# A decoder layer on eight cores: a new order for the steps of the last four row tiles

### What does this kernel compute?

```python
def reference(x, ctx, Wq, Wk, Wv, Wproj, lq1, lk1, lq2, lk2, W1, b1, W2, b2, gamma, beta, rhs):
    x = x + differential_attention(ln(x), ...) @ Wproj.T     # 16 causal maps of 32 columns, 8 heads of 64
    q = ln(x)                                                # cross attention, one head of 512
    a = softmax(q @ ctx.T / sqrt(512)) @ ctx
    z = ln(q + a) * gamma + beta
    f = relu(z @ W1.T + b1) @ W2.T + b2
    x = x + ln(f + z) * gamma + beta
    q8, s = int8_by_row(ln(x))                               # absmax / 127 of each row, rounded
    return x + (q8 @ int8_by_column(rhs)) * s * rhs_scale
```

### What does the change do?

Only the last four rows of the table WHEN differ, so the order of the steps of tiles 4 to 7 in each engine's list. Before, the four tiles went through each step together, a slot apart, several steps of different tiles in one slot. After, tiles 4 and 5 go through their steps first, tiles 6 and 7 follow some steps behind, and no two steps of TensorE share a slot. No instruction is added or taken away.

```diff
     (71, 73, 76, 79, 81, 85, 88, 90, 93, 96, 100, 103),
-    (105, 107, 109, 110, 111, 113, 116, 118, 121, 124, 127, 128),
-    (106, 108, 110, 111, 112, 114, 117, 119, 122, 125, 129, 130),
-    (107, 109, 111, 112, 113, 115, 118, 120, 123, 126, 129, 130),
-    (108, 110, 112, 113, 114, 116, 119, 121, 124, 127, 130, 131),
+    (105, 107, 110, 113, 117, 120, 124, 126, 128, 131, 136, 137),
+    (106, 108, 112, 115, 119, 123, 127, 129, 132, 134, 140, 142),
+    (109, 111, 118, 122, 130, 133, 138, 141, 144, 146, 150, 151),
+    (114, 116, 121, 125, 135, 139, 143, 145, 147, 149, 152, 153),
 ]
```

### Where does the old version spend its time?

How to read it: one execution, slowest core, us unless ns; L and a number is a source line. 1 busy time by engine, 2 the same in 40 slices (tenths; PEclk the granted TensorE clock), 3 DMA queues, 4 the chain that set the end, 5 groups by cost and what they waited for, 6 DMA issues and landing times.

```text
span 530.3 us, 6886 instructions; the slowest of 8 cores (522.5 to 530.3 us)
## 1 busy us (share of the span) xinstructions
PE 454.3 (86%) x2241; PEld 205.5 (39%) x2241; DVE 362.9 (68%) x638; ACT 203.9 (38%) x394; POOL 235.5 (44%) x283
## 2 busy tenths in 40 slices
PE   2889989879799998999889999999783998999633
PEld 1444444435344422344344434444231444455311
DVE  3569699868567665666645878796866643466894
ACT  3545332465566655445242253263230223112000
POOL 2226344526466667755435617445462410131133
PEclk9998878768778889999999999999995998999976
DMA  8667730582773313112020020200010200000001
GB/s 230 226 167 210 125 99 0 118 202 80 148 207 101 90 50 82 45 36 80 1 66 15 1 59 21 61 1 20 1 40 1 80 0 1 0 1 0 2 20 59
DMA packets 34179, 36.43 MB, mean 69 GB/s; under 512 B 5472, under 2 KB 23904, under 8 KB 34144
## 3 DMA queue, kind: packets, MB, share of 16 engines
q1 hardware_dynamic: 34144, 36.00, 25.8%
HBM read 29.69 MB, written 6.29 MB: 68 GB/s over the span
## 4 chain that ended last, share of the span: by engine, by line
PE 46%; DVE 19%; POOL 10%; issue 8%; DMA 7%; ACT 4%; SPq 3%; POOLq 0%; DVEq 0%; ACTq 0%
PE bank L693 9%; PE bank L705 8%; PE bank L721 8%; PE bank L633 7%; DMA shared<-in_ctx 5%; POOL attend_sb L977 5%; PE bank L619 3%; PE bank L549 2%; PE bank L684 2%; DVE small L1184 2%; POOL head_fac L1411 2%; POOL o_all L1399 1%; POOL o_all L1406 1%; PE bank L712 1%; DMA qk_scratch<-shared 1%
## 5 line engine op out<-in xcount | busy, mean ns | idle before, releaser
L852 ACT ACTIVATE attend_sb<-bank 128x512 f32<-128x512 f32 (+1 forms) x192 | 84.3, 491 | 103.5 <-PE bank L621 66.2
L977 POOL TENSOR_TENSOR attend_sb<-attend_sb 128x512 f32<-128x512 f32 (+3 forms) x80 | 83.4, 1043 | 51.2 <-ACT attend_sb L852 34.8
L633 PE MATMUL bank<-attend_sb,v_all 128*64 128x512 f32 (+3 forms) x384 | 90.7, 554 | 2.1 <-ACT attend_sb L858 1.1
L977 DVE TENSOR_TENSOR attend_sb<-attend_sb 128x512 f32<-128x512 f32 (+3 forms) x80 | 59.1, 739 | 18.7 <-ACT attend_sb L852 12.4
L619 PE MATMUL bank<-attend_sb 128*128 128x512 f16 (+1 forms) x192 | 57.7, 354 | 9.3 <-ACT attend_sb L852 4.4
L549 PE MATMUL bank<-shared 128*128 128x512 f16 x192 | 52.9, 443 | 3.0 <-DVE shared L1036 3.0
L1428 POOL TENSOR_TENSOR small<-small,eps 128x1 f32<-128x1 f32 x32 | 7.5, 234 | 93.3 <-DVE small L1186 93.3
L619 PEld LDWEIGHTS bank<-attend_sb 128*128 128x128 f16 x192 | 18.9, 101 | 46.0 <-ACT attend_sb L852 20.0
L549 PEld LDWEIGHTS bank<-shared 128*128 128x128 f16 x192 | 21.0, 110 | 31.6 <-issue 21.1
L705 PE MATMUL bank<-shared 128*128 128x512 f16 x144 | 32.1, 379 | 0.2 <-DVE shared L1178 0.2
L721 PE MATMUL bank<-shared 128*128 128x512 f16 x144 | 32.1, 379 | 0.0
(11 more groups left out here) (184 smaller groups left out, 833.2 us busy)
## 6 DMA issues: line engine op xcount, KB each, us to landing
attend_sb<-qk_scratch SPq DMA_DIRECT2D x160, 64.0 KB, 2.1
shared<-in_ctx SPq DMA_DIRECT2D x16, 256.0 KB, 6.0
qk_scratch<-shared SPq DMA_DIRECT2D x16, 256.0 KB, 3.7
shared<-in_x SPq DMA_DIRECT2D x14, 256.0 KB, 3.2
attend_sb<-in_L_xattn_W_t SPq DMA_DIRECT2D x4, 512.0 KB, 7.1
shared<-in_ctx_t SPq DMA_DIRECT2D x8, 256.0 KB, 6.7
out<-shared SPq DMA_DIRECT2D x6, 256.0 KB, 2.0
attend_sb<-in_L_attn_Wq_t SPq DMA_DIRECT2D x2, 512.0 KB, 5.9
```

The costliest lines, as they stand in the source:

```text
L633: last = pe.matmul(o_ps[m * VD:(m + 1) * VD, q0:CHUNK], v_all[:, j, h * VD:(h + 1) * VD], probs_of(p, j, m), start=(j == 0), stop=(j == ke ...
L852: act.activation(probs_of(p, j, m), s_ps(n)[:, span(p, j):CHUNK], ACT.Exp, scale=MAP_SCALE).then_inc(expd, 1)
L977: eng.tensor_tensor(acc, acc, probs_of(p, j, m), ALU.add).then_inc(added[m], 1)
```

### How fast was the old version?

| what | before |
|---|---|
| time, median of 3 runs | 535.9 us (534.7 to 545.24) |
| profiled execution, span of the slowest core | 530.3 us |
| spans of the eight cores | 522.5 to 530.3 us |
| PE (TensorE) busy | 454.3 us (86%) |
| DVE (VectorE) busy | 362.9 us (68%) |
| ACT (ScalarE) busy | 203.9 us (38%) |
| POOL (GpSimd) busy | 235.5 us (44%) |

### What happened to the run time?

New time over old: 1.0237, so slower.

| | before | after |
|---|---|---|
| time, median of 4 executions each | 535.44 us | 548.25 us |
| ratio after / before, 95% interval | | 1.0237 (1.0174 to 1.0300) |
| profiled execution, span of the slowest core | 530.3 us | 549.6 us |
| spans of the eight cores | 522.5 to 530.3 us | 538.8 to 549.6 us |
| PE busy | 454.3 us (86%) | 457.6 us (83%) |

A forecast was written before the change was run, and what follows sets the result against it. Tail bound by TensorE until about 497 us, then VectorE. Tile 6's W2 product would end at 499.5 us, 508.5 with gaps of 12 for 3; 27 more gives 535.5, 5 above before. Forecast 540.0 us, range 531.0 to 549.0.

The forecast's parts named there:

- the strongest rival: Over the whole tail: every gap also lowers the clock; with six such gaps and longer waits 549 us; slower 0.23.
- the likeliest class: Whole kernel's time within 2% of before, chance 0.69, beside faster 0.08 and slower 0.23.
- two ends behind the last W2 products are cheaper than four: After the last W2 products: VectorE takes 6.4 to 7.6 us per tile's end; two ends instead of four stand there.
- the forecast end: From tile 6's W2 product's end: 5.8 us held up, 4.4 product, some 9 tile 7's end, 7.9 last stretch: 27.
- gaps of 12 us in place of 3: TensorE before tile 6's W2 product ends: in-order VectorE list opens gaps of 3, 1, 2, 4 and 2 us.
- The low clock behind the new gaps: TensorE products behind gaps: slowed as the score product was, 6.74 us in place of 5.34; way to slower by over 2%.
- the work moved ahead: Before tile 6's W2 product ends: integer products of tiles 4 and 5 now come ahead of it, 2 us.

### Why was the prediction right in its direction and short in its size?

The prediction's claim was that the change gains nothing: it forecast 540.0 us, with 531 to 549 as the range, and the kernel took 548.25 us, 2.4% above before. That is inside the range only at its upper edge, which the strongest rival had set; the rise is some three times the forecast one (12.8 us against 4.1, or 5.2 by the prediction's sum), and the likeliest class, within 2% at 0.69, is one that the interval of 1.7 to 3.0% does not settle. The main cause of the loss: tiles 4 and 5 now finish beside the cross attention of tiles 6 and 7, and VectorE, which serves its list in order, is full there and has the copies that TensorE waits for behind the two ends. Until tile 6's W2 product ends, TensorE is idle for 16.1 us against 3.2 before, and some 3 us more go to the low clock behind the gaps; the shorter end gives back only 4.3 us. The tail went from 122.3 to 136.3 us.

- *VectorE works off the ends of the tiles in series, so two ends behind the last W2 products are cheaper than four.* Right. From the end of tile 6's W2 product to the end it took 28.6 us against 32.9; the prediction had 27. It is a gain of 4.3 us and not of two ends of 7 us, for with two tiles left their own chain of steps through VectorE, GpSimd, ScalarE and TensorE is what remains. That the wait of tile 7's W2 product costs little was shown: with the copy that it waits for put ahead of tile 6's end, its gap fell from 5.5 to 2.0 us and the stretch only from 28.6 to 27.2. Of the 1.6 us by which the forecast end was short, most is tile 7's end: some 9 us forecast, 10.3 measured, with one normalisation of 1.48 us in place of 0.55 beside a GpSimd addition.
- *With two tiles in flight, gaps of 12 us in place of 3 open before that.* The step that was mis-sized. The places were right, one by one: 3 us forecast at tile 6's projection, 3.96 measured (at tile 4's turn just before it, which waits for the same PSUM bank); 1 at tile 4's values, 1.11 measured; 2 and 4 around tile 7's values, 1.51 and 4.74 measured; 2 before the last up products, 1.46 measured. Left out were the wait of tile 4's integer product for its copy, 1.38 us, and four small ones of 0.35 to 0.56 us: 16.1 in all. Moving one turn of tile 6 two slots up took 5.2 us off the tail; leaving some 3.3 us of VectorE work out of each of the two ends took 5.0 off, 3.2 of it gap; so both the order of the list and its fullness are shown as causes. A third part is seen in the rows and not tested by a run of its own: in the stretch ahead of tile 7's value product one VectorE step of tile 5's end takes 1.68 us in place of 0.75, beside a GpSimd addition for tile 6. The new order brought the two together.
- *The low clock behind the new gaps was kept out of the sum, as the way to slower by over 2%.* It belonged in the sum. Behind the gap of 3.96 us the projection took 4.44 us in place of 2.75 on six of eight cores, behind 4.28 to 4.74 us tile 7's value product 6.6 to 8.2 in place of 5.34. By the medians of these products that is 3.9 us, against 1.5 that the kernel before pays at its own score product. With both gaps filled by products that nobody reads, both ran at full speed and the tail was 2.5 us shorter. The forecast that every gap lowers the clock was too strong: behind the gaps of 1.1 and 1.4 us the products kept full speed.
- *Sum.* The tail was forecast 5.2 us longer and is 14.0 longer: gaps 4 more than thought (12.8 against 9), the end 1.6, the work moved ahead 0.4, and about 3 that are left over, of which the products at the low clock make 2.4. The time that the prediction gave for its strongest rival, 549 us, is the one that came, by gaps and clock together. It had every gap lower the clock; of the new ones ahead of tile 6's W2 product two did, so that its figure fits so closely is in part luck.

What stays open is the rest. With three steps put earlier (tile 6's first turn, the turn of tile 7's probabilities, tile 7's last turn) the tail is 126.5 us, still 4.3 above before; the gap of 2.4 us that remains ahead of tile 6's turn and tile 7's value product, with that product at 7.5 us, was not taken apart further, and whether an order by pairs exists that beats 122.3 us was not tried.

On the queue the Trainium skill agrees: its page "PSUM — Partial Sum Buffer", section "Engine vs sequencer instructions", calls the queues of ScalarE, VectorE and GpSimd strict first in, first out. The trace shows what this costs here: the copy for tile 7's value product ran at 499.7 us, though its source was turned by 491.5 us and ScalarE was done with it at 492.6.

### What carries over to other kernels?

When work is moved to fill idle time of one engine, walk the in-order list of the engine that serves it: how full it is in the new place, and what now stands ahead of the small copies on which the bottleneck engine waits. Here 4.3 us gained at the end cost 12.8 us of new waits in the middle. Put the copies that the next product needs ahead of the long per-tile chains (two such moves took 2.5 and 5.2 us off the tail here), and count the low clock behind a gap as a term of the sum, not as a risk: here it cost nothing to 1.7 us behind a gap of 4.0 us, and 1.3 to 2.8 us behind one of 4.3 to 4.7 us, by the core.

### What did the runs show of the hardware?

The same gap doesn't always cost the same. With part of VectorE's work in two ends left out every core had a gap of 3.09 to 3.10 us before the same product of 24 matmuls; it took 5.34 us on three cores, the time that it has at full clock (2.4 GHz), 7.03 on two and about 8.3 on three; on these three the granted clock of the product's stretch was 0.64, so part of it ran at 1.2 GHz. In the kernel before, a gap of 2.46 us ahead of tile 6's score product was followed by a product of 6.07 to 7.03 us on seven cores and of 5.34 us on one. The products behind gaps of 1.1 and 1.4 us in the changed kernel kept full speed. There, too, 3.97 us of idle time ahead of tile 4's turn and tile 6's projection left it at 2.75 us on one core, and it took 3.70 on another and 4.44 on six. The Trainium skill, page "TensorE: Matmul & The Clock Gate", section "What's actually happening", has the activity monitor running freely, without a restart at the kernel's start, so that the moment of the change of level varies between runs; the spread of the eight cores agrees with that.

Some VectorE steps take much longer beside a GpSimd addition of 128x512. The same gamma step takes 0.75 us alone and 1.68 us with such an addition beside it; cut to 8 of 512 columns it still took 1.15 us and ended within 0.02 us of the addition; a normalisation took 1.48 us in place of 0.55. Copies out of a PSUM bank and the statistics of a norm kept their 0.69 us beside such additions. No run moved the addition away, so that it is the cause was not tested.

Within a run the tail is far steadier than the time: with three turns moved it was 126.1 to 126.9 us on eight cores whose spans went from 520.7 to 538.9 us. A change in one stage is judged better by that stage's own length on all cores than by the time.
